# Table preparation of two of three token chunks on GpSimd instead of VectorE, with new instruction orders

**Profiler page.** One profiled execution on the slowest core, in us unless ns is written; L12 is line 12 of the kernel. 1 busy time (PEld: TensorE's weight loads), 2 busy tenths in 40 slices (PEclk: granted clock), 3 DMA queues, 4 the chain that ended last, 5 costly groups with the idle time before them and its releaser, 6 DMA issues.

```text
span 334.1 us, 9100 instructions; the slowest of 8 cores (328.8 to 334.1 us)
## 1 busy us (share of the span) xinstructions
PE 217.0 (65%) x3760; PEld 177.0 (53%) x3760; DVE 210.4 (63%) x517; ACT 124.4 (37%) x293; POOL 63.0 (19%) x123
## 2 busy tenths in 40 slices
PE   0000101089939766658499776999899996679990
PEld 0000101089938755634399755747897853269850
DVE  4899959579997987896888962484396114201000
ACT  3786101596485343173445400153724003031000
POOL 1888889400000000210210000040000001000000
PEclk9999999999987956977769998799999999769997
DMA  6896000030000010001110142001000000100001
GB/s 133 223 236 167 0 0 2 0 72 2 2 0 3 3 51 4 2 2 49 40 11 2 33 62 56 2 2 31 4 0 2 4 5 2 31 2 0 2 0 31
DMA packets 7401, 10.63 MB, mean 32 GB/s; under 512 B 2240, under 2 KB 4160, under 8 KB 7360
## 3 DMA queue, kind: packets, MB, share of 16 engines
q1 hardware_dynamic: 7360, 10.05, 12.7%
HBM read 9.26 MB, written 0.79 MB: 30 GB/s over the span
## 4 chain that ended last, share of the span: by engine, by line
PE 56%; POOL 16%; issue 9%; ACT 8%; DVE 7%; DMA 1%; SPq 1%; POOLq 0%; ACTq 0%; DVEq 0%
PE ps L1888 33%; PE ps L2073 9%; POOL wdn L1421 4%; PE ps L2041 3%; PE ps L2031 2%; PE ps L2015 2%; POOL wdn L1418 2%; PE ps L2006 2%; PE ps L1997 1%; POOL wdn L1471 1%; PE ps L1883 1%; ACT xm L1822 1%; ACT L1556 1%; DMA wdn<-in_coef 1%; PE ps L2032 1%
## 5 line engine op out<-in xcount | busy, mean ns | idle before, releaser
L1888 PE MATMUL ps<-x2T_sg,wgu 128*128 128x128 f32 x528 | 67.9, 289 | 1.4 <-ACT x2T_sg L1828 1.4
L1888 PEld LDWEIGHTS ps<-x2T_sg,wgu 128*128 128x128 f32 x528 | 65.2, 203 | 4.9 <-issue 2.4
L1903 PE MATMUL ps<-tab 128*32 128x32 f32 x384 | 5.7, 225 | 50.8 <-DVE tab L1133 50.8
L2073 PE MATMUL ps<-wdn,hid 128*128 128x512 f32 x66 | 33.0, 622 | 0.1
L1888 PE MATMUL ps<-xT,wqkv 128*128 128x128 f32 x192 | 30.7, 320 | 3.6 <-issue 1.9
L1903 PEld LDWEIGHTS ps<-tab 128*32 128x32 f32 x384 | 5.0, 137 | 52.8 <-DVE tab L1133 50.9
L1888 PEld LDWEIGHTS ps<-xT,wqkv 128*128 128x128 f32 x192 | 28.4, 230 | 6.5 <-issue 4.0
L1391 DVE TENSOR_TENSOR hid<-x2T_sg,ps 128x256 f32<-128x256 f32 (+1 forms) x18 | 7.0, 393 | 32.7 <-ACT x2T_sg L1837 32.6
L1556 ACT ACT_TABLE_LOAD x20 | 25.7, 1283 | 1.1 <-PEq L2085 0.7
L1837 ACT ACTIVATE x2T_sg<-ps 128x256 f32<-128x256 f32 (+1 forms) x18 | 6.6, 365 | 36.3 <-PE ps L1888 36.3
L2041 PE MATMUL ps<-wo,arena 128*128 128x512 f32 x24 | 14.8, 760 | 6.7 <-issue 3.7
(11 more groups left out here) (269 smaller groups left out, 491.0 us busy)
## 6 DMA issues: line engine op xcount, KB each, us to landing
wqkv<-in_wqkv SPq DMA_DIRECT2D x1, 2048.0 KB, 10.0
code<-in_dnp SPq DMA_DIRECT2D x5, 256.0 KB, 3.2
code<-in_gup SPq DMA_DIRECT2D x6, 192.0 KB, 3.5
wg<-in_wg SPq DMA_DIRECT2D x1, 1024.0 KB, 17.8
wo<-in_wo SPq DMA_DIRECT2D x1, 1024.0 KB, 7.3
out<-htok SPq DMA_DIRECT2D x24, 32.0 KB, 1.7
x2T_sg<-in_gus SPq DMA_DIRECT2D x24, 24.0 KB, 3.0
drdi<-in_dns SPq DMA_DIRECT2D x3, 128.0 KB, 5.4
```

Source lines behind the costliest of these rows:

```text
L1888: i = pe.matmul(dst, left(k), right(k), start=(k == 0), stop=(k == n - 1))
L1903: i = pe.matmul(out_[:, col:col + NB], left, right, start=True, stop=True)
L2073: i = pe.matmul(ps[:, 6, :], hid[:, k, :], wdn[:, k, :], start=(k == 0), stop=(k == KF - 1))
```

**Timings so far.**

| what | value |
|---|---|
| time, median of 3 runs (range) | 337.09 us (336.69 to 339.05) |
| the profiled execution: its time, its span | 335.96 us, 334.1 us |
| PE, PEld busy | 217.0 us (65%), 177.0 us (53%) |
| DVE busy | 210.4 us (63%), 517 instructions |
| ACT busy | 124.4 us (37%) |
| POOL busy | 63.0 us (19%), 123 instructions |
| chain that ended last | PE 56%, POOL 16%, issue 9%, ACT 8%, DVE 7% |

**Computes.**

```python
def tok(log_dt, B, A_re, A_im, C, L):            # H = 192 tokens, N = 64 states, L = 512 channels
    dt = jnp.exp(log_dt)
    A = -jnp.exp(inv_A_real) + 1j * A_imag
    dtA = A * dt[:, None]
    C = B * C * (jnp.exp(dtA) - 1.0) / A
    V = jnp.exp(dtA[:, :, None] * jnp.arange(L))
    return 2.0 * jnp.einsum('chn,hnl->chl', C, V).real

h = tok(...)                                     # (16, 192, 512)
h = h + attention(layernorm(h))                  # qk, v, gate projections, causal conv of 4 taps,
                                                 # delta rule over 192 tokens, RMS norm, output projection
h = h + ffn(layernorm(h))                        # vals(4 bit) * scale -> silu(gate) * up -> down -> RMS norm
```

**Modification.** The four pieces `angles`, `lead`, `params` and `coefs` of chunks 1 and 2 are made by POOL; those of chunk 0 stay on DVE. POOL's versions use a scratch of their own (`turns`, in the tile `hid`), and two fused DVE operations are split, since POOL's take the form tensor-with-scalars and tensor-with-tensor (`moved` adds a constant, `scaled` multiplies by one, both a tensor_scalar). The first use of `hid` waits until all chunks' first states are made. The orders of DVE, ACT and PE are drawn anew.

```diff
@@ program @@
+        turns = hid[:].rearrange("p k n -> p (k n)")[:, 0:NK * TC]
@@ dve_order @@
             steps()
+            unpack(0)
             phases()
+            scale(0, 0)
+            scale(0, 1)
             angles(0)
             radii()
-            unpack(0)
             fractions()
+            scale(0, 2)
+            lead(0)
             drives()
-            lead(0)
             params(0)
+            begins()
+            unpack(1)
+            scale(0, 3)
             coefs(0)
...
             rows_(0)
             normalise(0)
-            angles(1)
-            scale(0, 3)
-            lead(1)
-            params(1)
-            scale(1, 0)
-            coefs(1)
+            scale(1, 2)
+            scale(1, 3)
             gates(0, 0)
+            gates(0, 1)
             level(2, 0)
-            gates(0, 1)
             level(2, 1)
-            angles(2)
             level(2, 2)
             level(3, 0)
             level(3, 1)
             level(3, 2)
-            params(2)
-            lead(2)
+            scale(2, 0)
+            expand(0, 0)
+            scale(2, 1)
             rows_(1)
-            unpack(2)
-            expand(0, 0)
             normalise(1)
...
@@ pool_order @@
             drives()
             root(0, 0)
+            angles(1)
+            lead(1)
+            params(1)
+            coefs(1)
+            angles(2)
+            lead(2)
+            params(2)
             root(1, 0)
+            coefs(2)
             output(0)
@@ pe_order @@
-            build(2)
-            convolve(3)
             convolve(4)
             convolve(5)
             norms(0)
+            build(2)
             convolve(6)
+            convolve(7)
             build(3)
-            convolve(7)
             spread(0, 0)
@@ vector: hidden @@
+                dve.wait_ge(a_begin, NCH)
                 dve.wait_ge(f_y, c)
@@ gpsimd @@
+            def angles(c):
+
+                pool.wait_ge(const_in, 16 * N_CONST)
+                pool.wait_ge(a_begin, c)
+                pool.wait_ge(a_lead, c)
+                pool.wait_ge(a_dup, c)
+                ts = slice(c * TC, (c + 1) * TC)
+                step(pool.tensor_tensor(turns.rearrange("p (k t) -> p k t", t=TC), u1[:, ts].unsqueeze(1).to_broadcast([P, NK, TC]),
+                                        multiple.unsqueeze(2).to_broadcast([P, NK, TC]), ALU.mult))
+                for o, (first, last) in enumerate(((0, 3), (3, 4), (4, 5), (5, NK))):
+                    go(pool.tensor_scalar(trg[:, first * TC:last * TC], turns[:, first * TC:last * TC], offs[:, o:o + 1], ROUND, ALU.add, ALU.add))
+                settle()
+                step(moved(trg[:], trg[:], -ROUND))
+                pool.tensor_tensor(trg[:], trg[:], turns, ALU.subtract).then_inc(a_ang, 1)
+
+            def lead(c):
...
+                step(scaled(t[:, 5:11], t[:, 5:11], 2.0))
+                go(pool.tensor_tensor(coef[:, :, 0, :, 0, 0], t[:, 5:8], power[:, 1:4, ts], ALU.mult))
+                pool.tensor_tensor(coef[:, :, 0, :, 1, 0], t[:, 8:11], power[:, 5:8, ts], ALU.mult).then_inc(a_lead, 1)
+
+            def params(c):
...
+                go(pool.tensor_tensor(tmp, power[:, 0, ts], power[:, 1, ts], ALU.mult))
+                go(pool.tensor_tensor(st[:, :, 0, 0, 1], power[:, 0, ts], t[:, 0], ALU.mult))
+                go(pool.tensor_tensor(t[:, 3:5], t[:, 3:5], power[:, 5, ts].unsqueeze(1).to_broadcast([P, 2, TC]), ALU.mult))
+                go(pool.tensor_tensor(st[:, :, 0, 1, 0], power[:, 1, ts], t[:, 1], ALU.mult))
+                settle()
+                go(pool.tensor_tensor(low, t[:, 3].unsqueeze(1).to_broadcast([P, B, TC]), dr[:, ts].rearrange("p t b -> p b t"), ALU.mult))
+                go(pool.tensor_tensor(high, t[:, 4].unsqueeze(1).to_broadcast([P, B, TC]), di[:, ts].rearrange("p t b -> p b t"), ALU.mult))
+                go(pool.tensor_tensor(st[:, :, 0, 1, 1], tmp, t[:, 2], ALU.mult))
+                settle()
+                pool.tensor_tensor(st[:, :, 1, 1, :].rearrange("p t b -> p b t"), low, high, ALU.add).then_inc(a_begin, 1)
+
+            def coefs(c):
+
+                pool.wait_ge(a_neg, c + 1)
+                pool.wait_ge(a_lead, c + 1)
+                go(pool.tensor_tensor(coef[:, :, 1, :, :, 1], coef[:, :, 0, :, :, 0], coef[:, :, 1, :, :, 0], ALU.mult))
+                pool.wait_ge(a_sq, c + 1)
+                settle()
+                pool.tensor_tensor(coef[:, :, 0, :, :, 1], coef[:, :, 0, :, :, 1], coef[:, :, 1, :, :, 0], ALU.add).then_inc(a_coef, 1)
```

More of the change, by code:

```diff
@@ L257, in dve_order @@
             level(3, 2)
-            params(2)
-            lead(2)
+            scale(2, 0)
+            expand(0, 0)
+            scale(2, 1)
             rows_(1)
-            unpack(2)
-            expand(0, 0)
             normalise(1)
+            scale(2, 2)
             expand(0, 1)
+            unpack(3)
+            expand(0, 2)
+            relate(0, 0)
             factors(0, 1)
[L266 to L270, removed]
             relate(0, 1)
             invert(0, 0)
+            relate(0, 2)
+            invert(0, 1)
             gates(1, 0)
-            invert(0, 1)
             invert(0, 2)
+            factors(0, 0)
             residual(0, 0)
-            scale(1, 3)
-            relate(0, 2)
+            factors(0, 2)
+            gates(1, 1)
             fade(0, 0)
-            factors(0, 2)
-            take_(1, 0, 1)
-            scale(2, 0)
             advance(0, 0)
-            gates(1, 1)
+            level(4, 0)
             fade(0, 1)
             residual(0, 1)
-            coefs(2)
+            take_(1, 0, 1)
             take_(1, 0, 2)
             advance(0, 1)
-            level(4, 0)
+            take_(1, 0, 3)
             residual(0, 2)
-            take_(1, 0, 3)
+            scale(2, 3)
+            level(4, 1)
             fade(0, 2)
             advance(0, 2)
-            level(4, 1)
+            fade(0, 3)
+            level(4, 2)
             residual(0, 3)
[L297 to L300, removed]
             level(5, 0)
[L302 to L313, removed]
             scale(3, 0)
@@ L316, in dve_order @@
             scale(3, 2)
+            output(0, 0)
+            advance(0, 3)
+            expand(1, 0)
+            level(5, 1)
+            expand(1, 1)
+            output(0, 1)
+            output(0, 2)
+            level(5, 2)
+            take_(1, 1, 1)
+            expand(1, 2)
             scale(3, 3)
             relate(1, 0)
-            take_(1, 1, 1)
+            attend(0)
             take_(1, 1, 2)
-            relate(1, 1)
-            relate(1, 2)
+            rows_(2)
+            unpack(4)
@@ L323, in dve_order @@
+            scale(4, 0)
             normalise(2)
             take_(1, 1, 3)
-            invert(1, 0)
+            relate(1, 1)
+            scale(4, 1)
+            factors(1, 1)
             hidden(0, 0)
[L327 to L331, removed]
             residual(1, 0)
             factors(1, 0)
+            scale(4, 2)
+            scale(4, 3)
+            hidden(0, 1)
+            invert(1, 0)
+            invert(1, 1)
@@ L334, in dve_order @@
+            hidden(0, 2)
+            invert(1, 2)
+            relate(1, 2)
             fade(1, 0)
+            hidden(0, 3)
+            gates(2, 0)
             factors(1, 2)
[L336 to L345, removed]
             unpack(5)
             scale(5, 0)
-            advance(1, 1)
+            advance(1, 0)
@@ L349, in dve_order @@
             scale(5, 1)
             scale(5, 2)
+            residual(1, 1)
+            fade(1, 1)
+            scale(5, 3)
+            hidden(0, 4)
+            advance(1, 1)
             residual(1, 2)
-            scale(5, 3)
+            unpack(6)
+            hidden(0, 5)
+            fade(1, 2)
+            scale(6, 0)
             gates(2, 1)
-            hidden(0, 3)
-            unpack(6)
-            fade(1, 2)
             advance(1, 2)
+            unpack(7)
+            residual(1, 3)
@@ L372, in dve_order @@
             output(1, 1)
+            down(0)
             output(1, 2)
-            down(0)
             expand(2, 0)
             expand(2, 1)
+            expand(2, 2)
             attend(1)
             relate(2, 0)
+            take_(2, 1, 1)
+            take_(2, 1, 2)
             relate(2, 1)
             invert(2, 0)
-            expand(2, 2)
+            invert(2, 1)
+            invert(2, 2)
             hidden(1, 0)
-            take_(2, 1, 1)
-            take_(2, 1, 2)
+            relate(2, 2)
             take_(2, 1, 3)
-            invert(2, 1)
             hidden(1, 1)
-            invert(2, 2)
             factors(2, 1)
+            factors(2, 0)
+            factors(2, 2)
             residual(2, 0)
-            factors(2, 0)
-            relate(2, 2)
+            hidden(1, 2)
             fade(2, 0)
-            hidden(1, 2)
-            factors(2, 2)
+            advance(2, 0)
+            fade(2, 1)
+            residual(2, 1)
```

(181 more changed lines are left out.)

102 lines of the change are left out of this document (48 added, 54 removed).

**Forecast.** The prediction took VectorE to set the pace from 60 to 165 us and TensorE to be the limit afterwards. It summed 2 + 5 - 1 = 6 us less, or 331 us, and predicted 331.5 us, range 325 to 340.

**Outcome.** The edit cost 1.7% of the run time.

The changed kernel takes 343.22 us (median of 4 runs, 342.49 to 344.69) where the kernel before takes 337.68 us (4 runs, 336.69 to 339.05): a ratio of 1.0167, 95% interval 1.0114 to 1.0219. It is slower by 1.7%, and the forecast of 331.5 us (325 to 340) missed.

The account below looks back on a forecast made before the run.

Parts of the forecast that it names:

- Levels 2 and 3 take 14 us, the first expansion near 97 us: From about 76 us VectorE waits some 6 us, needs 14 us for the levels, expands near 97 instead of 99.
- GpSimd's own speed: Chunk 1's pieces on GpSimd: angles 6 to 7 us, as much for the rest; coefficients near 82 us, not 73.
- Waiting for the codes at the start is mostly hidden, 1 us: At the start, unpacking waits for codes, mostly hidden by the wait for GpSimd's parameters at 61 us; 1 us lost.
- 5 us of decoding and coefficients gone from the path up to 165 us: After the first expansion, about 5 us of decoding and coefficients leave the path up to 165 us.
- The rival: VectorE's work beside GpSimd stretches its pieces: coefficients near 90 us, expansion 5 us later, start 2 us, 342 us; chance 0.18.

**Why the prediction was wrong.**

**The main cause.** GpSimd makes chunk 1's angles, leading coefficients, first states and coefficients in 18.5 us (69.0 to 87.5), where VectorE took 9.5 (63.3 to 72.9, with two decodes of 0.95 us and the waits for ScalarE included). It does so while VectorE has nothing else that its fixed order lets it start: VectorE waits 10.2 us for TensorE and 5.9 us for ScalarE, which in its turn waits for these pieces. They lie on the way to levels 2 and 3 (the table doublings of chunk 1), and chunk 2's pieces queue behind them on the same slow engine. Putting pieces back on VectorE in the changed kernel shows it (time over that of the kernel before on the same chip; in brackets the start of chunk 1's norm):

| who makes the pieces, under the new orders | chunk 2 on GpSimd | chunk 2 on VectorE |
|---|---|---|
| chunk 1 on GpSimd | 1.0167 (123.0 us), the change | 1.0047 (114.9 us) |
| chunk 1 on VectorE | 0.9931 (112.6 us) | 0.9899 (111.4 us) |

Chunk 1 on GpSimd costs 2.4% (1.0167 against 0.9931), or 1.5% when chunk 2 is on VectorE. Chunk 2 on GpSimd costs 1.2% behind chunk 1 and 0.3% alone, the last within overlapping intervals. With neither, the kernel takes 331.68 us against 335.31 for the one before: the new orders gain 1.0%, and the move loses 2.7% (1.0167/0.9899 = 1.027). The gain depends on where VectorE makes the pieces: in another placement, in which chunk 2's leading coefficients came only behind chunk 1's norm and ScalarE waited 6.4 us for them, the ratio was 1.0148.

**The sum, term by term.** The prediction added 2 us (first expansion, which opens chunk 0's delta rule on VectorE, near 97 instead of 99 us) and 5 us (work gone from there to 165 us), and took off 1 us for the start. In the profiled executions the first expansion came 12.8 us later (111.6 against 98.8), the late start included; from there to chunk 0's second norm it took 67.0 us instead of 65.6, so 1.4 more; and the rest, which the prediction left as it was, took 7.1 us less. Together the span is 7.1 us longer (341.2 against 334.1).

**"Levels 2 and 3 take 14 us, the first expansion near 97 us": the step that failed.** VectorE was to wait some 6 us for chunk 1's coefficients, from 76 to 82 us. It waited 5.9 us already for ScalarE, which had itself waited for GpSimd's angles, and 1.2 us more for the coefficients, so the levels began at 87.7 us. They took 17.2 us, and the expansion came at 111.6 us, behind a decode that waited 5.9 us for TensorE. Beside the levels GpSimd made chunk 2's angles, and each engine held the other up: GpSimd's four tensor-with-scalars operations took 6.80 us instead of 3.44, and single VectorE operations 2.15 and 1.42 us instead of 0.68 and 0.42. With VectorE making those angles itself, the same levels took 16.9 us, angles included. So the offload freed no VectorE time in this stretch. The prediction looked for the slowdown on GpSimd's side only. The Trainium skill, "SBUF — State Buffer", section "SBUF: two separate sides", says that a VectorE operation with two SBUF inputs and a GpSimd operation that reads SBUF take one port pair for the whole instruction, so that the one that comes second waits; by that rule both sides pay. One pair of this trace agrees: 1.42 us instead of 0.42 for a VectorE operation that begins 0.23 us behind a GpSimd one of 1.37 us. Another does not: beside GpSimd's addition of a constant from 95.8 to 97.8 us VectorE ran, behind one such operation of 0.92 us, two in 0.41 and 0.42 us, as fast as without GpSimd.

**GpSimd's own speed: the end of the work was right, its parts were not.** The prediction put chunk 1's coefficients at 82 us, 19 us after VectorE's start at 63.3 us, and they took 18.5. But its parts, 6 to 7 us for the angles and as much for the rest, add up to 12 to 14 us, and it names no term for the missing 5 to 7 us. The angles took 8.7 us, the wait for their sines 1.7, the rest 8.1. That the total fits is in part luck. It ended at 87.5 instead of 82 us because it began at 69.0.

**"Waiting for the codes at the start is mostly hidden, 1 us": missed, its price not separated.** The first norm's transposes came 5.1 us late. VectorE waited 3.4 us for the scales, its table doublings slid beside GpSimd's own parameters, and GpSimd's operations from 45 us to the first root took 22.1 us instead of 16.3. With VectorE's and ScalarE's start of before, the transposes came 4.4 us earlier and the time was 1.0206 of before, no better: the decoding that moved behind the norm ran beside chunk 1's angles instead and stretched them. And with all pieces on VectorE the kernel was 1.0% faster than before although its first norm still started at 71.9 us.

**ScalarE's fixed order was left out of the sum.** It stood 12.6 us at chunk 2's sines, waiting for GpSimd's angles, with the evacuation of chunk 0's values behind them, for which TensorE waited 8.4 us. With these sines moved to behind that evacuation the wait was gone, the first expansion came at 105.6 instead of 111.6 us, and the ratio was 1.0117 instead of 1.0167: about a third of the loss, with overlapping intervals. Under the orders of before the same kind of stand, there at chunk 1's sines, came ahead of the first projections' input (evacuated at 75.9 instead of 67.6 us), and the move alone cost 4.0%.

**"5 us of decoding and coefficients gone from the path up to 165 us": missed.** From the first expansion to chunk 0's second norm the changed kernel took 67.0 us and the one before 65.6. Even with all pieces on VectorE under the new orders it took 65.1. So no run showed these 5 us. The part behind the norm, which the prediction expected to stay, shrank by 7.1 us. It was 162.6 to 165.9 us in all kernels with the new orders, whoever made the pieces, against 169.7 before; but with the orders of before and the move alone it was 166.5 too, so how much of it the orders gave is not separated.

**The rival was close, in part by luck.** The way to slower that the prediction named (VectorE's work stretches GpSimd's, chunk 1's coefficients near 90 us, levels and expansion 5 us later, start 2 us later, 342 us in all) came out at 87.5 us and 343.2 us. But chunk 1's angles themselves were hardly stretched, the expansion slipped by 12.8 us, where the rival has 5 us and 2 us for the start, and the 7.1 us that the part behind the second norm gave back brought the total near 342. It got 18% for want of a count of who waits for these pieces.

**What to carry to other kernels.**

Before work is moved to a slower engine, follow its result to its readers and ask what the freed engine can do in the meantime: here it idled 16 us. Only work that nobody waits for soon (chunk 2's, once it no longer queued behind chunk 1's) could be moved nearly free (0.3%). Read the fixed orders of third engines too, since one piece that waits for the moved result holds up everything behind it. And count an operation that runs beside the busy engine as work taken from both: 2.8 us of VectorE work moved away came back as levels of 17.2 instead of 14.0 us.

**What the runs showed of the hardware.**

- VectorE is slowed by GpSimd too, and by much: operations of 16 columns that took 0.17 to 0.18 us took 1.52 us (a copy, at 76.3 us) and 1.03 us (a multiply, at 85.0 us) while GpSimd ran 704- and 384-column operations. The two rows of the kernel before show GpSimd's side, 1.22 us beside VectorE and 0.37 alone.
- With VectorE idle, GpSimd took 1.37 us for a 704-column multiply that VectorE did in 0.89, and 3.44 us for four operations with scalars over the same 704 columns that VectorE did in 0.98. The estimate of 1.4 us for one multiply held; one addition of a constant over 704 columns took 1.98 us, more than the multiply. The Trainium skill, "GPSIMD Engine Reference", section "3.1 Elementwise — side-by-side cycle accounting", has a tensor-with-tensor addition 1.96 times as slow as VectorE's at 2048 columns; here the ratio is 1.5 for the multiply and 3.5 for the operations with scalars.
